# Placing the joined 32-row inverses on the diagonal of the 64-row ones: by two DMA transfers per item in place of two ScalarE copies

## The chip, the cores and the metric

The kernel runs on 8 cores of one Trainium2 chip. The time is the device time of the slowest core in microseconds, over several executions of the same program. The cores share no data: each computes one half of one of four sequences, so all run the same instructions on different inputs.

## What is computed

One block of a model for 4 sequences of 1024 tokens with 256 channels: a layer norm with a modulation by a condition, a gated delta-rule attention, a gated residual, a second layer norm, a SiLU-gated feed-forward part and a second gated residual. The attention is nearly all of the time. Cut to what matters:

```
mixed = silu(causal_conv1d(h @ W_qkv))          # 16 key heads, 32 value heads, 128 channels each
q, k = l2norm(query) / sqrt(128), l2norm(key)
for t in tokens:                                 # per value head, state is 128 x 128
    state = state * exp(g_t)
    delta = beta_t * (v_t - k_t @ state)
    state = state + outer(k_t, delta)
    out_t = q_t @ state
out = (rmsnorm(out) * gamma * sigmoid(z)) @ W_out
```

The recurrence is done in chunks of 128 tokens. Within a chunk the deltas solve a triangular system, so each chunk of each value head needs the inverse of a 128 x 128 unit triangular matrix.

## The kernel before

**Items.** A core has its sequence in two halves of 512 tokens: the first is only carried through for the state (a "prefix" item, even number), the second is its own (a "full" item, odd number). One item is one half of one key head: 4 chunks by 2 value heads, so 8 matrices ("units") of 128 x 128. There are 32 items, 0 to 31. Everything is float32.

**The inverse of an item** grows in steps. The DVE solves the 16-row diagonal blocks in 30 small steps (`solve_step`, L1565 and L1568). SyncE carries blocks through scratch memory in HBM for it: `blocks_out` (from `lt`), then `solved_back` (to `t16t`). On TensorE, `join16` and `make32` build inverses of 32 rows in the bank `J`. ScalarE copies them to `t32` (`joined32`, L887; partition 32b+i holds row i of block b, for all 8 units). From `t32` three things go on:
- `join32` on TensorE, which multiplies it by the coupling blocks (L2377);
- the DVE turns each 32 x 32 block (`turned32`, L1589), and SyncE's `diagonals_in` places the four turned blocks on the diagonal of the 128-row result `minv` with four transfers (L390). `make64` on TensorE (L2388) waits for all four (`mdiag`);
- `diagonal64` on ScalarE (L892) places the first two blocks on the diagonal of the 64-row tile `t64`, 64 x 8 x 64 numbers, which `join64` on TensorE (L2401) reads. Its lower left block comes from the DVE (`lower64`).

After `join64`, `make128` (L2409) and one ScalarE copy the item's inverse stands, and the recurrence over its four chunks runs: `key_product`, `w_rows`, `state_product`, and for full items the output (`query_product`, `output_product`, `z_row`, `to_value_channels`, `project_out`).

**Order.** Each engine has its own program, written by hand: a `head`, a `slot` that is repeated (one prefix and one full item in each of several stages of progress, `p, f` the newest, `f3` the oldest), and a `tail` written out for items 25 to 31. Engines wait for each other by semaphores alone and run in their written order. SyncE issues nearly all DMA transfers, in one queue; an issue whose condition is not met holds all behind it. In a slot it does, by turns, for a full and a prefix item: load of the weights `wc`, `solved_back`, load of the decay rows into `gm` (`load_rows`, L345), `diagonals_in`, `blocks_out`. In the tail, `load_rows(i31)` and `load_wc(i29)` stand directly ahead of `diagonals_in(i28)`.

Of the kernel before, what the change touches and what calls it, by code (L numbers as in the profile page):

```python
# [27 lines left out]
ACT = mybir.ActivationFunctionType  # L28
# [17 lines left out]
BL = 32  # L46
# [95 lines left out]
def adaln_block(nc, x, has_prefix, w_qkv, w_ba_in, w_c, conv_in, dt_bias, a_log, gamma, w_gu, w_down, cond, w_mod, out):  # L142
    ctx = ExitStack()

    def sb(name, shape, dt=F32):
        return ctx.enter_context(nc.sbuf_tensor(name, shape, dt))

    def sem(name):
        return ctx.enter_context(nc.semaphore(name))

    def need(eng, sem, value):

        if value > 0:
            eng.wait_ge(sem, value)

    with ctx:
# [67 lines left out]
        t32 = sb("t32", [P, NU, BL])  # L224
# [5 lines left out]
        t64, q2s = t64_q2[0:64, :, :], t64_q2  # L230
# [56 lines left out]
        S = {n: sem(n) for n in names.split()}  # L287
# [18 lines left out]
        i0, i1, i2, i23, i24, i25, i26, i27, i28, i29, i30, i31 = (Item(n) for n in (0, 1, 2, 23, 24, 25, 26, 27, 28, 29, 30, 31))  # L306

        def unit(h, c):
            return h * NC + c
# [9 lines left out]
        def _(sp):  # L319
# [28 lines left out]
            def diagonal(b):  # L348
                return slice(b * BL, (b + 1) * BL)
# [34 lines left out]
            def diagonals_in(v):  # L384

                n = v.n
                sp.wait_ge(S["t32_turned"], n + 1)
                need(sp, S["w_done"], (n - 1) * NC)
                for b in range(NBL):
                    sp.dma_start(minv[v.p][diagonal(b), :, diagonal(b)], turned[diagonal(b), :, :]).then_inc(S["mdiag"], 16)  # L390
# [6 lines left out]
            def slot(p, f, p1, f1, p2, f2, p3, f3, f4):  # L397

                if f3 is not None:
                    load_wc(f3)  # L400
                    solved_back(f3)
                if f2 is not None and f2.n + 1 < ITEMS:
                    load_rows(Item(f2.n + 1))
                if f3 is not None:
                    diagonals_in(f3)
                if f2 is not None:
                    blocks_out(f2)
                if p2 is not None:
# [359 lines left out]
        def _(act):  # L768
# [74 lines left out]
            def tanh(a, i):  # L843
                act.activation(th[:, i, :], cv[:, i, :], ACT.Tanh, scale=0.5)._wait_ge(S["conv_tap"], a.tap(i, 3)).then_inc(S["th_ready"], 1)  # L844
# [21 lines left out]
            def q_square(s, c):  # L866

                need(act, S["ssq_eps"], s.f)
                act.activation(squares_q[:, c, :], PB[0][:, c * P:(c + 1) * P], ACT.Square, scale=float(P) ** 0.5,
                               accum_out=sums[:, c:c + 1])._wait_ge(S["qt_done"], s.f + 1).then_inc(S["ssq_ready"], 1)  # L870
# [10 lines left out]
            def blocks_of(bank, rows=slice(0, P)):  # L881
                return bank[rows, 0:NU * BL].rearrange("p (u i) -> p u i", u=NU)

            def joined32(d):
                need(act, S["q1_done"], d.n)
                need(act, S["t32_turned"], d.n)
                act.activation(t32[:, :, :], blocks_of(J), ACT.Copy)._wait_ge(S["t32_done"], d.n + 1).then_inc(S["t32_ready"], 1)  # L887

            def diagonal64(d, b):
                need(act, S["q2_done"], d.n)  # L890
                blk = slice(b * BL, (b + 1) * BL)
                act.activation(t64[blk, :, blk], t32[blk, :, :], ACT.Copy)._wait_ge(S["t32_ready"], d.n + 1).then_inc(S["t64_diag"], 1)  # L892

            def coupling32(d):
                need(act, S["m12_done"], d.n)
                act.activation(q1s[:, :, :], blocks_of(J), ACT.Copy)._wait_ge(S["q1_done"], d.n + 1).then_inc(S["q1_ready"], 1)

            def joined64(d, b):
                lo, mid = 64 * b, 64 * b + BL
                act.activation(minv[d.p][lo:mid, :, mid:mid + BL], blocks_of(J, slice(lo, mid)), ACT.Copy  # L900
                               )._wait_ge(S["m12_done"], d.n + 1).then_inc(S["m12_ready"], 1)
# [15 lines left out]
            def decayed_q(c, j):  # L917

                act.wait_ge(S["scq_ready"], c.f * 2 + 2)
                need(act, S["o_ready"], c.f * NC + j)  # L920
                for h in range(2):
                    e = EGQ + h * NC + j
                    act.activation(tmpq[:, h, :], Q[:, h * P:(h + 1) * P], ACT.Copy, scale=sca[c.r][:, e:e + 1]
                                   )._wait_ge(S["qs_done"], c.f * NC + j + 1).then_inc(S["tq_ready"], 1)
# [11 lines left out]
            def values(c, j):  # L936

                need(act, S["pu_done"], c.f * NC + j)
                act.activation(us[:, :, :], X[:, 2 * P:4 * P].rearrange("p (h i) -> p h i", h=2), ACT.Copy
                               )._wait_ge(S["w_done"], c.n * NC + j + 1).then_inc(S["u_ready"], 1)  # L940

            def o_square(c, j, h):

                need(act, S["gt_ready"], c.f * NU + 2 * (j - 1))
                act.activation(squares_o[:, j % 2, h, :], ob[:, j % 2, h * P:(h + 1) * P], ACT.Square,  # L945
                               accum_out=ssq[:, j % 2, h:h + 1])._wait_ge(S["o_ready"], c.f * NC + j + 1).then_inc(S["sq_acc"], 1)

            def flush(c, j):

                need(act, S["y_done"], c.f * NC + j)  # L950
                act.activation(got[:, :, :], V[:, 0:2 * P].rearrange("p (h i) -> p h i", h=2), ACT.Copy,  # L951
                               scale=gamma_c[:, 0:1])._wait_ge(S["gtr_done"], c.f * NC + j + 1).then_inc(S["got_ready"], 1)

            def slot(p, f, p1, f1, p2, f2, p3, f3, f4):
# [15 lines left out]
                if p is not None:  # L970
                    raw_rows(p, 1)
                if f2 is not None:
                    diagonal64(f2, 0)
                    for e in range(0, 2):
                        joined64(f2, e)
                    diagonal64(f2, 1)
                if p2 is not None:
                    rest_values(p2, 3)
                if p is not None:
# [37 lines left out]
                if p1 is not None:  # L1017
                    joined32(p1)
# [5 lines left out]
                    v_rows(p, 1, 2, 4)  # L1024
                if f2 is not None:
                    o_square(f2, 1, 0)
                if p1 is not None:
                    diagonal64(p1, 0)
                if f2 is not None:
                    o_square(f2, 1, 1)  # L1030
                if p1 is not None:
                    diagonal64(p1, 1)
                if f is not None:
                    raw_rows(f, 0)
                if f2 is not None:
# [66 lines left out]
                if f1 is not None:  # L1102
                    joined32(f1)
# [5 lines left out]

            def tail():  # L1110

                for e in range(0, 2):
                    diagonal64(i27, e)
                flush(i25, 2)
                rest_values(i26, 2)
                decay(i30, 0, 0, 2)
# [41 lines left out]
                raw_rows(i31, 0)  # L1158
                first_tap(i31, 0)
                coupling32(i28)  # L1160
                diagonal64(i28, 0)
                values(i27, 2)
                rest_values(i27, 2)
                o_square(i27, 1, 0)
                decayed_q(i27, 2)
                raw_rows(i31, 1)
                o_square(i27, 1, 1)
                diagonal64(i28, 1)
                joined64(i28, 0)
                first_tap(i31, 1)  # L1170
                gates(i27, 1)
# [29 lines left out]
                q_square(i31, 0)  # L1201
                coupling32(i29)
                tanh(i31, 2)
                diagonal64(i29, 0)
                for e in range(0, 2):
                    joined64(i29, e)
                diagonal64(i29, 1)
                q_square(i31, 1)
                flush(i27, 2)
                rest_values(i28, 3)  # L1210
# [11 lines left out]
                values(i29, 1)  # L1222
                v_rows(i31, 0, 0, 2)
                o_square(i29, 0, 0)
                diagonal64(i30, 0)
                decayed_q(i29, 1)
                o_square(i29, 0, 1)
                diagonal64(i30, 1)
                tanh(i31, 3)
                gates(i29, 1)  # L1230
                values(i29, 2)
# [16 lines left out]
                rest_values(i30, 1)  # L1248
                joined32(i31)
                o_square(i29, 3, 1)  # L1250
                diagonal64(i31, 0)
                flush(i29, 1)
                rest_values(i30, 2)
                v_rows(i31, 0, 2, 4)
                coupling32(i31)
                diagonal64(i31, 1)
                flush(i29, 2)
                for e in range(0, 2):
                    joined64(i31, e)
# [909 lines left out]
        def _(pe):  # L2169
# [222 lines left out]
            def join64(d, h):  # L2392

                n = d.n
                if h == 0:
                    pe.wait_ge(S["t21_ready"], n + 1)
                    pe.wait_ge(S["t64_diag"], n * 2 + 2)
                    pe.wait_ge(S["m12_ready"], n * 2 + 2)
                for c in range(NC):
                    u = unit(h, c)  # L2400
                    last = mm(J[64:P, u * 64:(u + 1) * 64], lt[d.l][0:64, u, 64:P], t64[:, u, :], start=True, stop=True)  # L2401
                if h == 1:
                    last.then_inc(S["q2_done"], 1)
# [580 lines left out]
```

## Time and profile before

| what | us |
|---|---|
| runs: median of 3 (lowest to highest) | 979.62 (976.84 to 1025.11) |
| profiled execution: span of the slowest core, core 0 | 974.8 |
| the 8 cores' spans | 961.2 to 974.8 |
| busy, core 0: TensorE / DVE / ScalarE / GpSimd | 915.6 / 816.9 / 749.6 / 384.3 |

The profiled execution is told by its span, from the first to the last instruction; the runs are timed as a whole, and the fastest of them is 2.0 us above the span. Rows of the trace are of core 0 where no core is named, with times in microseconds from the start of the span. A row of the chain of waits is time in which that instruction, and nothing else, held up the end.

### The profile page before, as it was taken

How to read it: one execution, taken by the hardware profiler on the slowest of the kernel's cores; microseconds unless marked ns; L12 is line 12 of the kernel's file. 1: busy time of each engine (PE TensorE's matmuls, PEld its weight loads, DVE VectorE, ACT ScalarE, POOL GpSimd, SP SyncE). 2: the span in 40 equal slices, each digit the busy share in tenths (PEclk: the TensorE clock that was granted, in tenths of full speed). 3: DMA queues.
4: the chain of work that ended last, by engine and by line, in shares of the span. 5: the costliest groups of instructions: out<-in, count | busy, mean ns of one | idle time of the engine just before them, and what ended most of it. 6: DMA issues, size and time to landing. Idle time of an engine off the chain costs nothing.

```text
span 974.8 us, 33102 instructions; the slowest of 8 cores (961.2 to 974.8 us)
## 1 busy us (share of the span) xinstructions
PE 915.6 (94%) x10804; PEld 679.1 (70%) x10804; DVE 816.9 (84%) x2420; ACT 749.6 (77%) x2372; POOL 384.3 (39%) x636
## 2 busy tenths in 40 slices
PE   5867989999999999999999999999999999998898
PEld 4544667776677777777777777677777777676687
DVE  4687989999899999999999999799989899884352
ACT  2666878898878888888989888788888898865420
POOL 2121234444344535354444444343534452524400
PEclk9867999999999999999999999999999999999999
DMA  5123232323223141423232323224132322223200
GB/s 167 49 60 91 64 84 64 87 63 87 45 68 88 41 110 43 103 53 86 65 85 65 87 66 88 45 40 116 40 106 50 84 62 49 58 29 102 88 0 22
DMA packets 185176, 68.20 MB, mean 70 GB/s; under 512 B 172816, under 2 KB 173328, under 8 KB 184752
## 3 DMA queue, kind: packets, MB, share of 16 engines
q1 hardware_dynamic: 183712, 65.31, 28.1%
q8 instruction: 89, 1.46, 0.6%
q10 hardware_dynamic: 1296, 0.79, 0.3%
q14 instruction: 79, 0.65, 0.3%
HBM read 54.79 MB, written 7.08 MB: 63 GB/s over the span
## 4 chain that ended last, share of the span: by engine, by line
PE 75%; DVE 8%; issue 6%; ACT 6%; DMA 3%; POOL 1%; SPq 0%; DVEq 0%; ACTq 0%; POOLq 0%
PE pb L2269 17%; PE x_ L2445 6%; PE v_ L2327 5%; PE y L2343 5%; PE x_ L2420 5%; PE x_ L2457 4%; PE pb L2292 4%; PE pb L2315 3%; PE q_ L2465 3%; PE j_ L2409 3%; PE q_ L2430 2%; PE j_ L2401 2%; PE j_ L2367 2%; PE j_ L2356 2%; DVE cv_th L1496 2%
## 5 line engine op out<-in xcount | busy, mean ns | idle before, releaser
L1496 DVE SCALAR_TENSOR_TENSOR cv_th<-raw,conv_par,cv_th 128x512 f32<-128x512 f32 x336 | 249.4, 747 | 23.0 <-ACT cv_th L832 21.6
L2269 PE MATMUL pb<-ht,wa 128*128 128x512 f32 (+1 forms) x512 | 241.9, 576 | 3.7 <-ACT vs L878 2.5
L1568 DVE TENSOR_TENSOR tinv<-tinv,solve_tmp 64x15 f32<-64x15 f32 (+7 forms) x480 | 115.2, 240 | 6.3
L2269 PEld LDWEIGHTS pb<-ht,wa 128*128 128x128 f32 x512 | 90.5, 198 | 41.4 <-issue 34.8
L1565 DVE TENSOR_TENSOR solve_tmp<-blocks,tinv 64x15 f32<-64x15 f32 (+7 forms) x480 | 111.3, 232 | 6.4
L933 ACT ACTIVATE us_end<-x_,sca 128x128 f32<-128x128 f32 x224 | 70.7, 371 | 44.2 <-PE x_ L2445 42.8
L828 ACT ACTIVATE raw<-pb 128x512 f32<-128x512 f32 x112 | 66.4, 592 | 29.5 <-PE pb L2269 28.7
L588 POOL TENSOR_TENSOR gt<-ob,sg 128x256 f32<-128x256 f32 x64 | 47.8, 746 | 103.9 <-PE v_ L2338 101.6
L840 ACT ACTIVATE dec<-gm,table 128x128 f32<-128x128 f32 x256 | 86.7, 402 | 2.5 <-POOL gm L540 1.4
L832 ACT ACTIVATE cv_th<-pb,conv_par 128x512 f32<-128x512 f32 x112 | 87.3, 779 | 0.5
L594 POOL TENSOR_SCALAR ssq<-ssq 128x2 f32<-128x2 f32 x64 | 26.2, 410 | 148.7 <-ACT squares_o L945 147.8
L1604 DVE SCALAR_TENSOR_TENSOR rn<-x_,table,vs 128x128 f32<-128x128 f32 x224 | 70.0, 342 | 13.1 <-PE x_ L2420 10.5
L2420 PE MATMUL x_<-states,kt 128*128 128x256 f32 x224 | 71.5, 401 | 9.0 <-POOL states L575 3.3
L878 ACT ACTIVATE vs<-pb,sca 128x128 f32<-128x128 f32 x256 | 73.2, 404 | 8.7 <-PE pb L2315 8.6
L2445 PEld LDWEIGHTS x_<-rn,minv 128*128 128x128 f32 x448 | 62.1, 191 | 24.3 <-DVE rn L1604 12.4
L1618 DVE SCALAR_TENSOR_TENSOR states<-states,table,x_ 128x128 f32<-128x128 f32 x192 | 57.5, 339 | 25.1 <-PE x_ L2457 23.5
L2445 PE MATMUL x_<-rn,minv 128*128 128x128 f32 x448 | 72.7, 285 | 2.2 <-DVE rn L1604 1.9
L2457 PE MATMUL x_<-us_end,ktok 128*128 128x256 f32 x224 | 71.6, 402 | 1.3 <-ACT us_end L933 0.7
L844 ACT ACTIVATE cv_th<-cv_th 128x512 f32<-128x512 f32 x112 | 71.8, 641 | 0.6 <-DVE cv_th L1496 0.5
L2343 PE MATMUL y<-wc,got 128*128 128x256 f32 x256 | 67.7, 387 | 1.2 <-ACT got L951 1.2
L2327 PE MATMUL v_<-wc,ht 128*128 128x256 f32 x256 | 67.1, 386 | 0.0
L596 POOL TENSOR_TENSOR rr<-ssq,minus_half 128x2 f32<-128x2 f32 x64 | 59.0, 922 | 5.3
(196 smaller groups left out, 2048.8 us busy)
## 6 DMA issues: line engine op xcount, KB each, us to landing
wa<-w_qkv SPq DMA_DIRECT2D x32, 512.0 KB, 5.3
gm<-g_scratch SPq DMA_DIRECT2D x32, 512.0 KB, 4.5
wc<-w_c SPq DMA_DIRECT2D x16, 512.0 KB, 3.9
l_scratch<-lt SPq DMA_DIRECT2D x128, 32.0 KB, 1.7
t16t<-t_scratch SPq DMA_DIRECT2D x32, 128.0 KB, 2.4
minv<-turned SPq DMA_DIRECT2D x128, 32.0 KB, 2.0
blocks<-l_scratch SPq DMA_DIRECT2D x64, 32.0 KB, 2.1
t_scratch<-tinv SPq DMA_DIRECT2D x64, 32.0 KB, 1.9
```

The lines of the kernel that those rows point to most:

```text
L832: act.activation(cv[:, i, :], PB[i % 2][:, :], ACT.Identity, bias=conv_par[:, a.k, i, 4:5], scale=conv_par[:, a.k, i, 0:1])._wait_ge(S["pr ...
L840: act.activation(dec[:, u, :], gm[:, u, :], ACT.Exp, bias=scalar_of(a, LOG_COL, c, h))._wait_ge(S["rows_masked"], a.n + 1).then_inc(S["d_r ...
L878: act.activation(vs[r][:, unit(h, c), :], PB[h][:, c * P:(c + 1) * P], ACT.Copy, scale=sca[r][:, NK + c:NK + c + 1])._wait_ge(S["v_tr"], n ...
L1496: dve.scalar_tensor_tensor(out=cv[:, i, :], in0=raw[:, i, TAIL - j:TAIL - j + TOK], scalar=conv_par[:, a.k, i, j:j + 1], in1=cv[:, i, :], ...
L1565: step = dve.tensor_tensor(prod, coef, row, ALU.mult)
L1568: step = dve.tensor_tensor(rest, rest, prod, ALU.add)
L2269: last = mm(PB[i % 2][:, 0:tokens.stop - tokens.start], wa[a.p][:, k, i * P:(i + 1) * P], ht[a.half][:, k, tokens], start=(k == 0), stop=( ...
L2327: last = mm(V[:, j % 2 * 2 * P:(j % 2 + 1) * 2 * P], ht[1][:, k, j * C:(j + 1) * C], wz[c.w][:, k, :], start=(k == 0), stop=(k == KD - 1))
L2343: last = mm(Y[j // 2][:, j % 2 * D:(j % 2 + 1) * D], got[:, h, :], wo[c.w][:, h, :], start=False, stop=False, skip_group_check=True)._wait ...
L2420: ks = mm(X[:, 0:2 * P], kt[c.r][:, j * C:(j + 1) * C], states[:, c.k, :], start=True, stop=True)
L2445: last = mm(X[:, (2 + h) * P:(3 + h) * P], minv[c.p][:, unit(h, j), :], right, start=True, stop=True)._wait_ge(*ready)
L2457: mm(X[:, 0:2 * P], ktok[c.r][:, j, :], us_end[:, :, :].rearrange("p h i -> p (h i)"), start=True, stop=True)._wait_ge(*ready).then_inc(S[ ...
```

## The change

`t64`'s two diagonal blocks are written by two transfers of SyncE's queue at the head of `diagonals_in`, from `t32`. `diagonal64` and all its calls in ScalarE's `slot` and `tail` are gone. Each transfer adds 16 to the semaphore `t64_diag`, so an item adds 32, not 2, and `join64` waits for that; `joined32` waits until the transfers of the item before have been read out of `t32`. The two waits that `diagonal64` had (`t32` written, `t64` free) are now SyncE's.

```
             def diagonals_in(v):
                 n = v.n
+                sp.wait_ge(S["t32_ready"], n + 1)
+                need(sp, S["q2_done"], n)
+                for b in range(2):
+                    sp.dma_start(t64[diagonal(b), :, diagonal(b)], t32[diagonal(b), :, :]).then_inc(S["t64_diag"], 16)
                 sp.wait_ge(S["t32_turned"], n + 1)
                 need(sp, S["w_done"], (n - 1) * NC)
                 for b in range(NBL):
...
             def joined32(d):
                 need(act, S["q1_done"], d.n)
                 need(act, S["t32_turned"], d.n)
+                need(act, S["t64_diag"], d.n * 32)
                 act.activation(t32[:, :, :], blocks_of(J), ACT.Copy)._wait_ge(S["t32_done"], d.n + 1).then_inc(S["t32_ready"], 1)
-
-            def diagonal64(d, b):
-                need(act, S["q2_done"], d.n)
-                blk = slice(b * BL, (b + 1) * BL)
-                act.activation(t64[blk, :, blk], t32[blk, :, :], ACT.Copy)._wait_ge(S["t32_ready"], d.n + 1).then_inc(S["t64_diag"], 1)
...
             def slot(p, f, p1, f1, p2, f2, p3, f3, f4):
...
                 if f2 is not None:
-                    diagonal64(f2, 0)
                     for e in range(0, 2):
                         joined64(f2, e)
-                    diagonal64(f2, 1)
...
-                if p1 is not None:
-                    diagonal64(p1, 0)
                 if f2 is not None:
                     o_square(f2, 1, 1)
-                if p1 is not None:
-                    diagonal64(p1, 1)
...
             def tail():
-                for e in range(0, 2):
-                    diagonal64(i27, e)
                 flush(i25, 2)
...
                     pe.wait_ge(S["t21_ready"], n + 1)
-                    pe.wait_ge(S["t64_diag"], n * 2 + 2)
+                    pe.wait_ge(S["t64_diag"], (n + 1) * 32)
                     pe.wait_ge(S["m12_ready"], n * 2 + 2)
```

The calls for items 28 to 31 in the tail go in the same way.

## Rows read from the trace of the kernel before

**Rows 1.** The page, chain that ended last: its shares by engine.
```profile
PE 75%; DVE 8%; issue 6%; ACT 6%; DMA 3%; POOL 1%; SPq 0%; DVEq 0%; ACTq 0%; POOLq 0%
```

**Rows 2.** Windows: length; busy us (count) PE, PEld, DVE, ACT, POOL; clock, DMA, GB/s.
```profile
408.10:460.13 52.03, 51.74 (x657) 38.50 (x657) 48.82 (x146) 45.37 (x147) 23.80 (x39) 1.00 0.31 73
...
830.00:930.00 100.00, 89.15 (x1091) 67.56 (x1090) 61.70 (x191) 61.09 (x200) 41.31 (x82) 1.00 0.25 66
```

**Rows 3.** TensorE's waits, whole span: waiter, releaser, total us, times, longest.
```profile
PE pb L2278 <- ACT cv_th L832: 3.2, 3, 2.0
...
PE j_ L2388 <- DMA minv<-turned: 0.8, 1, 0.8
...
PE j_ L2409 <- ACT t_q L904: 0.2, 1, 0.2
```

**Rows 4.** The removed copy, and the transfers of `turned` (durations min/median/max in ns).
```profile
L892 ACT ACTIVATE t_q<-t 32x256 f32<-32x256 f32 x64 | 26.1, 407 | 0.8
...
L390 SPq DMA_DIRECT2D minv<-turned x128: 597/610/1794, 87.5 to 894.0; - x128
...
DMA to landing us min/median/max: 1.9/2.0/4.7
```

**Rows 5.** SyncE's own waits, whole span, columns as in rows 3.
```profile
SPq L387 <- DVE turned L1589: 190.8, 31, 10.6
```

**Rows 6.** Item 17, timeline (start, duration); its transfers (ns), their landings.
```profile
532.27 0.39 ACT L887 ACTIVATE t<-j_ 128x256 f32<-128x256 f32 x1
...
539.52 0.69 PE L2388 MATMUL j_<-minv,q1s 32*32 32x32 f32 x32
...
L390 SPq DMA_DIRECT2D minv<-turned x4: 603/608/1069, 533.4 to 535.4; - x4
...
DMA to landing us min/median/max: 1.9/2.4/2.5
```

**Rows 7.** Item 7, the same.
```profile
278.69 0.69 PE L2388 MATMUL j_<-minv,q1s 32*32 32x32 f32 x32
...
L390 SPq DMA_DIRECT2D minv<-turned x4: 603/607/1617, 272.5 to 274.4; - x4
...
DMA to landing us min/median/max: 1.9/2.8/4.0
```

**Rows 8.** Item 28, timeline and landings; brackets hold idle time and what ended it.
```profile
826.72 0.34 SPq L345 DMA_DIRECT2D gm<-g_scratch  x1
827.15 0.84 SPq L395 DMA_DIRECT2D wc<-w_c  x1
828.15 2.57 SPq L390 DMA_DIRECT2D minv<-turned  x4
...
833.98 0.69 PE L2388 MATMUL j_<-minv,q1s 32*32 32x32 f32 x32 [0.84 <-DMA minv<-turned]
...
837.40 1.14 PE L2401 MATMUL j_<-t_q,lt 64*64 64x64 f32 x16
...
DMA to landing us min/median/max: 3.6/4.0/4.7
```

**Rows 9.** Core 3: items 28 and 29 on TensorE, and a window behind the wait.
```profile
827.67 0.69 PE L2388 MATMUL j_<-minv,q1s 32*32 32x32 f32 x32 [1.55 <-DMA minv<-turned]
...
832.76 1.14 PE L2401 MATMUL j_<-t_q,lt 64*64 64x64 f32 x16
...
851.83 0.69 PE L2388 MATMUL j_<-minv,q1s 32*32 32x32 f32 x32
...
829.20:832.00 2.80, 2.80 (x9) 2.31 (x9) 2.43 (x9) 1.98 (x4) 0.00 (x0) 0.50 0.24 23
```

**Rows 10.** Core 0, item 29, timeline; and a piece of the chain.
```profile
852.72 2.56 SPq L390 DMA_DIRECT2D minv<-turned  x4
...
857.43 0.69 PE L2388 MATMUL j_<-minv,q1s 32*32 32x32 f32 x32
...
858.97 0.27 ACT t_q L892
```

More of the change, by code:

```diff
@@ L386, in diagonals_in @@
                 n = v.n
+                sp.wait_ge(S["t32_ready"], n + 1)
+                need(sp, S["q2_done"], n)
+                for b in range(2):
+                    sp.dma_start(t64[diagonal(b), :, diagonal(b)], t32[diagonal(b), :, :]).then_inc(S["t64_diag"], 16)
                 sp.wait_ge(S["t32_turned"], n + 1)
@@ L886, in joined32 @@
                 need(act, S["t32_turned"], d.n)
+                need(act, S["t64_diag"], d.n * 32)
                 act.activation(t32[:, :, :], blocks_of(J), ACT.Copy)._wait_ge(S["t32_done"], d.n + 1).then_inc(S["t32_ready"], 1)
[L889 to L892, printed above, removed]
             def coupling32(d):
@@ L972, in slot @@
                 if f2 is not None:
-                    diagonal64(f2, 0)
                     for e in range(0, 2):
                         joined64(f2, e)
-                    diagonal64(f2, 1)
                 if p2 is not None:
@@ L1026, in slot @@
                     o_square(f2, 1, 0)
-                if p1 is not None:
-                    diagonal64(p1, 0)
                 if f2 is not None:
                     o_square(f2, 1, 1)
-                if p1 is not None:
-                    diagonal64(p1, 1)
                 if f is not None:
@@ L1110, in tail @@
             def tail():
-                for e in range(0, 2):
-                    diagonal64(i27, e)
                 flush(i25, 2)
@@ L1160, in tail @@
                 coupling32(i28)
-                diagonal64(i28, 0)
                 values(i27, 2)
@@ L1167, in tail @@
                 o_square(i27, 1, 1)
-                diagonal64(i28, 1)
                 joined64(i28, 0)
@@ L1203, in tail @@
                 tanh(i31, 2)
-                diagonal64(i29, 0)
                 for e in range(0, 2):
                     joined64(i29, e)
-                diagonal64(i29, 1)
                 q_square(i31, 1)
@@ L1224, in tail @@
                 o_square(i29, 0, 0)
-                diagonal64(i30, 0)
                 decayed_q(i29, 1)
                 o_square(i29, 0, 1)
-                diagonal64(i30, 1)
                 tanh(i31, 3)
@@ L1250, in tail @@
                 o_square(i29, 3, 1)
-                diagonal64(i31, 0)
                 flush(i29, 1)
@@ L1255, in tail @@
                 coupling32(i31)
-                diagonal64(i31, 1)
                 flush(i29, 2)
@@ L2396, in join64 @@
                     pe.wait_ge(S["t21_ready"], n + 1)
-                    pe.wait_ge(S["t64_diag"], n * 2 + 2)
+                    pe.wait_ge(S["t64_diag"], (n + 1) * 32)
                     pe.wait_ge(S["m12_ready"], n * 2 + 2)
```

## The prediction

> **What bounds the kernel now.** I read the chain of waits first, for the engine on which the end hangs: TensorE holds 75% of it, ScalarE 6%, DMA 3% [rows 1]. ScalarE is the engine that the change relieves, so the next question is where in the span TensorE has idle time at all. The windows view answers it by stage. In a middle stretch of one slot (a prefix and a full item), TensorE is busy 51.74 of 52.03 us at the full granted clock, and ScalarE 45.37; in the last hundred microseconds TensorE is busy 89.15 of 100 [rows 2]. So nothing that frees ScalarE can give back more than some 0.3 us a slot in the middle, and all that can be won or lost lies where TensorE waits: in the head, in the tail, or in a wait that the change makes.
>
> The waits view of TensorE says who ended its idle stretches. ScalarE stands behind 11 groups with 16 waits and 13.6 us in all, from 3.2 us down to 0.2; one wait on the transfers of `turned` stands beside them, 0.8 us [rows 3]. That last row is small, and it is the one that decides here: it shows a place in which the queue that gets the new work is already the last to arrive.
>
> **What is removed.** 64 ScalarE copies (two an item, 32 items) of 407 ns, 26.1 us of ScalarE's busy time [rows 4]. Off the critical path that is worth nothing. In the chain just one of them shows, with 0.27 us, in item 29 [rows 10]. I count -0.3 us. The bounds: zero, and one copy (0.41 us) off each of the 16 waits on ScalarE, 6.6 us.
>
> **What is added.** On SyncE's queue two transfers an item, of the same shape as the four `minv<-turned`: 32 partitions, 8 runs of 32 numbers in each. One such issue holds SyncE 610 ns and lands 2.0 us after it (median) [rows 4]. 64 of them are 39 us on SyncE. They also add two conditions to its wait: `t32_ready` and `q2_done` of the item before. The second is over by then, since `make32` of an item stands behind `join64` of the last one in TensorE's order. The first is what SyncE stands for anyhow: it waits 190.8 us for `turned`, 31 times, 6.2 us each [rows 5]. TensorE's wait for `t64_diag` costs nothing: `join64` comes after `make64`, which waits for transfers issued later. The wait of `joined32` for the last item's two transfers is over some 20 us before.
>
> **What is moved: the four transfers of `turned`**, now behind the two new ones. In a normal item SyncE is idle for some 0.75 us between the end of the `t32` copy (532.27 + 0.39 = 532.66) and the first issue (533.4) [rows 6]. The first new issue falls into that gap and most of the second doesn't: 2 x 0.61 = 1.22 us, less some 0.6 us of idle time, so the four go 0.6 us later. There the last one is issued at 535.4 and lands by 537.9 at the latest (2.5 us, the longest of that item); `make64` on TensorE starts at 539.52 [rows 6]. The cover is 1.6 us and 0.6 of it goes: cost nothing. The items of the other parity (even) have more. Queued behind these four are `blocks_out` and then `solved_back`, each with a wait on the DVE of its own into which 0.6 us go; and the 6.2 us that SyncE stands before the next item's four [rows 5] take up what is left.
>
> Three places have no such cover.
>
> 1. **Item 28, the first of the tail's tight ones.** SyncE comes to it late: the row load and a 512 KB weight load are issued at 826.72 and 827.15, after the `t32` copy, and the four transfers only then, from 828.15 on [rows 8]. There is no idle gap to hide in, and these four are already held up by the two loads in the DMA engines: 3.6 to 4.7 us to landing, not 2.0. TensorE waits 0.84 us for them [rows 8]. Two more in front cost at most their issue, 1.22 us. But the first lands at 828.15 + 4.7 = 832.85 and the last at 830.11 + 3.6 = 833.7: they drain at 0.9/3 = 0.3 us each, faster than they are issued. The last new issue would be at 831.3, to land at 833.3 if nothing held it, earlier than 833.7; so the drain decides and the delay is 2 x 0.3 = **+0.6 us** (ends 0.6 and 1.25).
>
> 2. **The clock behind this wait.** With 0.84 us of idle time the granted clock stays at full speed; with the delay the gap is 1.4 us. On core 3 the gap at the same place was 1.55 us, and behind it the granted clock was 0.50, so 1.2 GHz: `make64` to `join64` took 832.76 - 827.67 = 5.09 us there against 837.40 - 833.98 = 3.42 us on core 0. That is 1.67 us, of which some comes back: to `make64` of item 29 core 3 took 24.16 us and core 0 took 23.45 [rows 8, 9, 10]. My gap of 1.4 is nearest to the 1.55 with the fall, so I take the fall: **+0.7 us** (ends 0 and 1.7).
>
> 3. **Items 29 to 31 and item 7.** Item 29: last transfer issued at 854.7, landed at 856.7, `make64` at 857.43 [rows 10]; 0.7 us of cover against 0.6. Items 30 and 31 are alike. I take 0.2 us for the three (ends 0 and 1). In item 7 a landing of 4.0 us eats the cover: last issue at 274.4, landed at 278.4, `make64` at 278.69 [rows 7]. There and in its like I take 0.4 us (ends 0 and 2).
>
> **Sum** against the profiled execution: -0.3 + 0.6 + 0.7 + 0.2 + 0.4 = **+1.6 us**, a span of 974.8 + 1.6 = 976.4. The runs shown have a median of 979.6, 4.8 above that span, and a fastest of 976.8, 2.0 above it; on the median the sum gives **981.2 us**.
>
> Item 28 is also the place for a rule that speaks against the change. The rows show that a transfer's 2.0 us overlaps with its neighbours': four issued over 2.57 us in item 29 land within about 2 us of their issue each [rows 10]. The Trainium skill (DMA: Bandwidth & Descriptors, in its anatomy of one DMA) gives each DMA a fixed cost of about 2.0 us whatever its size. As a latency the trace agrees, with 2.0; charged one after the other it would make the delay 4.0 us per item, and the sum would be that of the third rival.
>
> **The rivals.**
> - *ScalarE's relief pays.* If TensorE's waits on ScalarE shorten by half of the bound, -3.3 us, and item 28 is made good: 976.3. For it: 13.6 us of such waits, half of them in the head, and 6% of the chain. Against it: in the chain the copies have 0.27 us, and most of the head's waits lie before the first of them. Chance 0.28.
> - *The odd items lose their cover.* If the landings behind the row load (4.0 us in item 7) become common once two more transfers stand in the queue, each of the 16 odd items loses some 0.3 to 0.8 us, and gaps on TensorE in the middle are never given back: +5 to +13, about 988. Against it: in item 17 the landing was 2.5 us at most. Chance 0.16.
> - *The transfers serve one by one*, the one that ends slower. Place: the four transfers of `turned` in all odd items. A delay of 4.0 us less 1.6 of cover is 2.4 us on TensorE, 16 times: +38, 1018 us. It decides (over 2%, 19.6 us) once the delay passes 1.6 + 19.6/16 = 2.8 us. Against it: issues every 0.61 us with a landing of 2.0 each. [...] Chance 0.04.
> - *ScalarE bounds after all*, and all 26.1 us come back: 953.5. TensorE's 51.74 of 52.03 excludes nearly all of it. Chance 0.02.
>
> **How the numbers follow.** The forecast (+0.5 to +3.5) has 0.50. Its own range is 980 to 983, and the runs of one kernel lie 2.8 us apart (976.8 and 979.6). The range 975 to 987 takes in the first rival and the lower half of the second; out are the rest of it and the two big ones, about 0.15. A change of under 2% can't be told from none by such a measurement: faster 0.02, within 2% 0.94, slower 0.04.
>
> **What would show it.** On the changed profile: 64 fewer rows of the copy and ScalarE busy near 723.5; the waits of SyncE for `turned` shrunk and a wait for the `t32` copy in their place; the four transfers of a middle item starting 1.3 to 1.4 us after the `t32` copy, not 0.75; TensorE's busy time per slot unchanged with 0.3 us idle; at `make64` of item 28 a wait of about 1.4 us on core 0 (0.6 more than before on every core), and behind it a granted clock of one half on several cores. I am wrong if TensorE's wait for `turned` appears in many odd items, if item 28's wait grows by 1.2 rather than 0.6, or if the head shortens.

## The result, and the profile of the changed kernel

The changed kernel is slower: its time is 1.0096 times that of the kernel before, 95% interval [1.0052, 1.0141], so about +9.4 us on 979.85. Measured again later, beside other experiments, it was 1.0105 [1.0059, 1.0151]. (Its plain median of 6 runs, 999.62 us, is 2% higher because in some executions the cores of one die run at a lower granted clock; ratios leave out such runs, and means over cores leave out such dies, whose median clock is under 0.968.) The forecast was 981.2 with a range to 987; 979.85 x 1.0096 is 989.3. **The forecast was wrong**, and not by a stray term: it had the loss near 0.2%, and it is 1%.

The profiled execution has spans of 968.0 to 989.1 us (before: 961.2 to 974.8). The page of the slowest core, core 4, with busy time and share of each engine, the shares of the chain, and two DMA queues:

```profile
PE 920.7 (93%) x10804; PEld 683.7 (69%) x10804; DVE 817.8 (83%) x2420; ACT 727.8 (74%) x2308; POOL 387.5 (39%) x636
...
q1 hardware_dynamic: 201120, 67.41, 31.0%
q8 instruction: 89, 1.46, 0.6%
...
PE 72%; issue 7%; DVE 7%; DMA 6%; ACT 5%; SPq 2%; POOL 1%; DVEq 0%; POOLq 0%; ACTq 0%
```

The copies are gone: 64 instructions fewer and 727.8 us on ScalarE, not 749.6. In the chain DMA has risen from 3% to 6% and SyncE's queue from 0% to 2% [rows 1], while TensorE and ScalarE have fallen. The second DMA queue, q8, carries instructions, 89 loads of 16 KB; by their count, against 21,608 matmuls and weight loads, I take them for TensorE's. It will be needed.

TensorE's and SyncE's waits on core 4 (waiter, releaser, total us, times, longest):

```profile
PE j_ L2340 <- DVE t L1560: 7.1, 5, 3.0
PE j_ L2351 <- issue: 7.0, 5, 2.5
...
PE j_ L2372 <- DMA minv<-turned: 3.3, 2, 1.9
...
SPq L387 <- ACT t L892: 182.6, 31, 11.6
```

Lines have moved up by 16 or so: L2340 is `join16`, L2351 `make32`, L2372 `make64`, L892 the `t32` copy. The last row is what was foretold: SyncE now stands for the `t32` copy, 182.6 us, where it stood 190.8 for `turned` [rows 5]. The third row is the wait that [rows 3] had once with 0.8 us; it is there twice now.

**Where the time lies.** I cut every core's span at the starts of `make64` of items 0, 2, 26, 28, 30 and 31, and take the median of the 8 cores for each stage, in us (the stages of one core sum to its span, the medians nearly so):

| stage | before | after |
|---|---|---|
| start to item 0 | 97.3 | 96.3 |
| item 0 to 2 | 49.8 | 49.7 |
| item 2 to 26 | 628.8 | 632.7 |
| item 26 to 28 | 51.4 | 52.3 |
| item 28 to 30 | 43.0 | 45.7 |
| item 30 to 31 | 19.6 | 22.7 |
| item 31 to the end | 78.0 | 79.3 |

The last stage is left out: it is 78.0 to 78.1 on cores 4 to 7 as before, and 80.6 to 83.5 on cores 0 to 3, whose granted clock fell to 0.81 there for two or three stretches of 4 to 7 us, as on no core before. The 120 us from item 26 to 31 cost +6.7, of which 5.8 lie behind item 28, and the 630 us of the middle cost +3.9.

**Item 30** has what no core had before. Core 0 (start, duration; brackets hold idle time and what ended it):

```profile
870.51 1.25 SPq L390 DMA_DIRECT2D t_q<-t  x2
871.91 2.54 SPq L394 DMA_DIRECT2D minv<-turned  x4
877.25 0.69 PE L2372 MATMUL j_<-minv,q1s 32*32 32x32 f32 x32 [1.23 <-DMA minv<-turned]
```

and the landings of these four, with the DMA queues in the window from their last issue to the landing (873.8 to 877.1):

```profile
DMA to landing us min/median/max: 1.9/1.9/3.2
...
q8 instruction: 1, 0.02, 2.0%
```

All 8 cores wait there now, 1.23 to 1.69 us; before, none did. Three of them wait at item 31 too, where none did either: 0.89, 2.26 and 0.69 us on cores 2, 3 and 6. Core 3, item 31:

```profile
892.96 0.69 PE L2372 MATMUL j_<-minv,q1s 32*32 32x32 f32 x32 [2.26 <-DMA minv<-turned]
```

And behind item 30's wait the clock falls. Core 4, where the wait is 1.44 us, from `make64` of item 30 on (window: length, busy us (count) of PE, PEld, DVE, ACT, POOL, granted clock, DMA, GB/s):

```profile
886.96:901.10 14.14, 14.14 (x96) 11.77 (x96) 2.78 (x9) 5.14 (x16) 3.59 (x7) 0.52 0.23 51
901.10:911.07 9.97, 8.63 (x192) 6.25 (x191) 4.25 (x13) 3.96 (x14) 4.41 (x10) 1.00 0.19 30
```

The first 14.1 us run at a granted clock of one half (1.2 GHz), TensorE busy without a pause: 96 instructions where the next 10 us have 192. The stage to item 31 takes 24.1 us on this core; on core 0 of the kernel before it took 19.57 at the full clock:

```profile
877.31:896.88 19.57, 17.20 (x287) 12.92 (x286) 8.84 (x29) 10.03 (x34) 8.94 (x19) 1.00 0.21 46
```

### The profile page after: what moved, and what is told of

It is laid out like the page before. It is cut to its first block, busy times and chain, and to the rows that moved or that the text cites. A ratio compares the mean times of both kernels' runs of the same rounds, so it can differ in the third digit from the quotient of the medians.

```text
span 989.1 us, 33134 instructions; the slowest of 8 cores (968.0 to 989.1 us)
## 1 busy us (share of the span) xinstructions
PE 920.7 (93%) x10804; PEld 683.7 (69%) x10804; DVE 817.8 (83%) x2420; ACT 727.8 (74%) x2308; POOL 387.5 (39%) x636
## 3 DMA queue, kind: packets, MB, share of 16 engines
q8 instruction: 89, 1.46, 0.6%
## 4 chain that ended last, share of the span: by engine, by line
PE 72%; issue 7%; DVE 7%; DMA 6%; ACT 5%; SPq 2%; POOL 1%; DVEq 0%; POOLq 0%; ACTq 0%
PE pb L2253 16%; PE x_ L2429 6%; PE v_ L2311 5%; PE y L2327 5%; PE x_ L2404 5%; PE x_ L2441 4%; PE pb L2276 4%; PE pb L2299 3%; PE q_ L2449 3%; DMA t16t<-t_scratch 3%; PE j_ L2393 3%; PE q_ L2414 2%; PE j_ L2385 2%; PE j_ L2340 2%; PE j_ L2351 2%
## 5 line engine op out<-in xcount | busy, mean ns | idle before, releaser
L2253 PE MATMUL pb<-ht,wa 128*128 128x512 f32 (+1 forms) x512 | 238.6, 569 | 4.3 <-ACT vs L882 3.2
L1552 DVE TENSOR_TENSOR tinv<-tinv,solve_tmp 64x15 f32<-64x15 f32 (+7 forms) x480 | 117.3, 244 | 6.3
L933 ACT ACTIVATE us_end<-x_,sca 128x128 f32<-128x128 f32 x224 | 70.8, 372 | 51.4 <-PE x_ L2429 50.3
L598 POOL TENSOR_SCALAR ssq<-ssq 128x2 f32<-128x2 f32 x64 | 28.4, 444 | 148.8 <-ACT squares_o L945 148.0
L1588 DVE SCALAR_TENSOR_TENSOR rn<-x_,table,vs 128x128 f32<-128x128 f32 x224 | 70.0, 342 | 12.8 <-PE x_ L2404 10.3
L1522 DVE SCALAR_TENSOR_TENSOR lt<-kkm,nrk,dec 128x256 f32<-128x256 f32 x128 | 63.1, 504 | 0.2
```

The source lines that it names most:

```text
L1552: step = dve.tensor_tensor(rest, rest, prod, ALU.add)
L2253: last = mm(PB[i % 2][:, 0:tokens.stop - tokens.start], wa[a.p][:, k, i * P:(i + 1) * P], ht[a.half][:, k, tokens], start=(k == 0), stop=( ...
```

## The experiments

Ratios are to the kernel before, from runs on the same chip, with 95% intervals; they go by the slowest core. Beside them stands a second measure that uses all cores: their mean span, less that of the kernel before, with its standard error. "Ahead" and "behind" say where the new transfers stand to the four of `turned`.

| kernel | ratio | mean core, us |
|---|---|---|
| tail back on ScalarE | 1.0057 [1.0024, 1.0090] | +2.1 ± 1.1 |
| tail only by queue | 1.0107 [1.0041, 1.0173] | +4.7 ± 1.6 |
| all items, behind | 1.0029 [0.9978, 1.0079] | +3.1 ± 1.3 |
| relief alone | 0.9967 [0.9936, 0.9999] | -2.8 ± 1.1 |
| transfers and copies | 1.0075 [1.0025, 1.0125] | +4.3 ± 1.4 |
| item 30 only | 0.9985 [0.9895, 1.0075] | -0.3 ± 1.0 |
| copies by GpSimd | none / 1.0045 [1.0004, 1.0085] | -2.3 ± 2.0 / +3.3 ± 1.1 |
| GpSimd's queue | 0.9976 [0.9913, 1.0038] | +0.6 ± 1.4 |
| the change again | 1.0105 [1.0059, 1.0151] | +8.5 ± 0.9 |
| the change with cover | 1.0031 [0.9996, 1.0066] | +4.8 ± 1.0 |
| items 0 to 27, behind | 1.0002 [0.9960, 1.0043] | +2.6 ± 0.9 |

"By queue" means the two new transfers in place of the two copies. Waits named are TensorE's at `make64`; stages are medians of the 8 cores in one profile. The second measure isn't firm in every row: a small shift of the cut at 0.968 moves "item 30 only" between -0.3 and +2.4, "transfers and copies" between +4.3 and +6.2, the first run of the copies by GpSimd between -2.3 and -0.1, and the others by 0.7 or less.

**Items 0 to 27 by queue, 28 to 31 by ScalarE, and the reverse.**

```
+BY_QUEUE = frozenset(range(28))        # the other one: range(28, 32)
+                if n in BY_QUEUE:       # diagonals_in: wait for t32, two transfers
...
+                if d.n in BY_QUEUE:     # diagonal64: nothing to copy
+                    return
```

> Items 0 to 27 by the queue as in the changed kernel, items 28 to 31 by ScalarE's copies as before. Theory T (the loss is in the tail: the waits for the transfers of turned at make64 of items 28 and 30, and the half clock behind them): ratio to the kernel before 0.998 to 1.002, no wait over 0.9 us at make64 of item 30. Rival M (the extra transfers hold up loads in the middle, for which TensorE stands in make32 and the like): 1.005 to 1.009, with the tail as before. Rival C (the stalls in the middle are chance of an execution): 0.998 to 1.004, with such stalls on other cores in each profile.

> Items 0 to 27 by ScalarE's copies as before, items 28 to 31 by the queue. Theory T: ratio 1.006 to 1.010, waits at make64 of items 28 and 30 of 1.2 us or more on most cores and a half clock behind item 30's. Rival M: 1.001 to 1.003.

With the tail back on ScalarE there is no wait at item 30, and the stages are 43.4 and 19.6 us as before, but the ratio is 1.0057, in the range of rival M and not of theory T. With the tail alone by queue: 1.0107, waits of 1.06 to 1.64 us at item 30 on all cores and 0.78 to 2.56 at item 28, stages 45.4 and 21.8. Core 0, item 30, with the tail back:

```profile
881.60 2.68 SPq L401 DMA_DIRECT2D minv<-turned  x4
886.56 0.69 PE L2403 MATMUL j_<-minv,q1s 32*32 32x32 f32 x32
```

No bracket stands behind `make64`. So the wait comes with the tail's own transfers. But the loss isn't the tail's alone. By the mean of the cores the tail costs 4.7 us and the rest 2.1, and in these 2.1 most of ScalarE's relief is already set off.

**The new transfers behind the four of `turned`, all items.**

```
                 for b in range(NBL):
                     sp.dma_start(minv[v.p][...], turned[...]).then_inc(S["mdiag"], 16)
+                for b in range(2):
+                    sp.dma_start(t64[...], t32[...]).then_inc(S["t64_diag"], 16)
```

> All items by the queue, but the two new transfers issued behind the four of turned, not ahead of them. The transfers of turned go back to their old times, the blocks of the next item go 1.2 to 1.4 us later. Theory T: ratio 0.998 to 1.002, make64 of item 30 waits for nothing and item 28 as long as before (0.1 to 1.6 us); join64, which comes 2 to 3.4 us after make64, may wait up to 1 us in the tail. Rival M: still 1.005 to 1.009, as the traffic is the same.

The ratio falls to 1.0029, with an interval that takes in the ranges of both theories. Core 0, item 30:

```profile
868.34 2.79 SPq L396 DMA_DIRECT2D minv<-turned  x4
871.29 1.25 SPq L401 DMA_DIRECT2D t_q<-t  x2
...
873.35 0.69 PE L2403 MATMUL j_<-minv,q1s 32*32 32x32 f32 x32
```

The four start 0.61 us after the `t32` copy again, and `make64` has no wait (on one core of 8 it has one, 1.17 us). The order of the six transfers decides over the wait at `make64`, not their number. On three cores `join64` of item 31 waits 0.6 us for the new ones, now the last.

**Neither copies nor transfers.**

```
             def diagonal64(d, b):
+                return
-                    pe.wait_ge(S["t64_diag"], n * 2 + 2)
```

> Neither the copies nor the transfers: the two diagonal blocks of the 64-row tile keep their zeros, and join64 does not wait for them; this part of the inverse is left out. It shows what ScalarE's relief alone is worth. By the prediction's term (0.3 us) 0.998 to 1.001; by the first rival's half of the bound (3.3 us) 0.996 to 0.997.

0.9967: relief of ScalarE is worth 0.3%, some 3 us, without any transfer (by the interval 0.1 to 6.3 us, by the mean of the cores 2.8 ± 1.1). I had allowed 0.3. In the profile 1.6 us of it lie in the tail: the stages from item 28 to 30 and to 31 take 42.2 and 18.8 us, where they took 43.0 and 19.6. This kernel also leaves out `join64`'s wait for the copies, so it bounds what the changed kernel, which waits for the transfers, can get back.

**Only item 30 by queue.**

```
+BY_QUEUE = frozenset((30,))
```

> Only item 30 takes its diagonal by SyncE's two transfers; all other items keep the ScalarE copies. Theory T (the tail's new wait): in item 30 the four transfers of turned start about 0.9 us later, land behind a 16 KB load of instructions, TensorE waits 1.1 to 1.7 us for them at make64 of item 30 on all cores and falls to half clock behind it on several; ratio 1.003 to 1.005 (3 to 5 us). Rival (given back): the wait is there, but the 30 us behind it take it up; ratio 0.999 to 1.001.

All cores wait, 0.90 to 1.72 us, and the stage to item 31 takes a median of 22.3 us against 19.6. Core 4:

```profile
863.38 0.78 PE L2403 MATMUL j_<-minv,q1s 32*32 32x32 f32 x32 [1.53 <-DMA minv<-turned]
```

One item's two transfers are enough for wait and slow clock. The total doesn't show it: the interval of the ratio is wider than the effect looked for, and the mean of the cores lies between -0.3 and +2.4. So the rival (given back) isn't excluded, and I leave the price of this single item open.

**The transfers without the relief.**

```
+                for b in range(2):
+                    sp.dma_start(spare[diagonal(b), :, :], t32[diagonal(b), :, :]).then_inc(S["spare_in"], 16)
```

> The ScalarE copies stay, and SyncE also issues the two transfers per item, at the same place as in the changed kernel, but into a spare tile that nothing reads. If cost of the transfers and relief of ScalarE add up (relief measured 0.9967, change 1.0096), this is 1.011 to 1.015, with the waits at items 28 and 30 as in the changed kernel. Rival: the relieved ScalarE itself causes part of the loss (it starts other work earlier), so that with the copies kept the transfers cost less: 1.003 to 1.009.

1.0075, with waits at item 30 on all cores (1.23 to 1.68 us). Costs and relief should have summed to 1.011 or more; the point estimate lies under that and within the rival's range, though the interval reaches up to it. So it isn't shown that the changed kernel gets the relief at all: beside the transfers, the kernel with the copies is no slower than the one without. In the middle this kernel had less idle time than the changed one, which led to the last four runs.

**The copies by GpSimd, and the transfers by GpSimd's queue.** Both at places where GpSimd stood idle behind the `t32` copy.

```
+            def diagonal64(d):
+                pool.wait_ge(S["t32_ready"], d.n + 1)
...
+                    pool.tensor_copy(t64[blk, :, blk], t32[blk, :, :]).then_inc(S["t64_diag"], 1)
...
+                    pool.dma_start(t64[blk, :, blk], t32[blk, :, :]).then_inc(S["t64_diag"], 16)   # the other one
```

> The two copies per item are made by GpSimd (places chosen where it stood idle behind the t32 copy), none by ScalarE and no transfer is added. Theory R (relief is worth 0.3%, GpSimd has the room: 39% busy, each copy some 0.6 us): 0.995 to 0.999, no wait at items 28 and 30 beyond that of before. Rival: GpSimd and DVE get in each other's way or the copies delay the norms that GpSimd makes for ScalarE and TensorE: 1.000 to 1.006.

> The two transfers per item are issued by GpSimd, in its own queue, at the places of the last kernel; SyncE's queue is as before. Theory Q (the loss is the place in SyncE's queue, ahead of the transfers of turned and all behind them): no wait at item 30, item 28 as before, middle as without transfers; 0.996 to 0.999. Rival D (the extra transfers cost by their traffic, whoever issues them): the middle keeps its loss, 1.002 to 1.007. Third: GpSimd is held for a microsecond and more by each issue and delays its norms, visible as TensorE waits for gt.

> The kernel whose copies are made by GpSimd, once more, for its size: relief alone gave 0.9967, its one profile spans 958 to 971 us on the 8 cores where the kernel before had 961 to 975. Expected 0.995 to 0.999 if the relief is real; 1.000 to 1.002 if that profile was luck.

By GpSimd's queue: 0.9976, no wait at item 30 on 7 of 8 cores. With the same traffic the loss is gone once SyncE's queue doesn't carry it; whether the relief is there is open (0.9967 would be all of it, but the mean of the cores is +0.6 ± 1.4). Its stage from item 30 to 31 is 22.0 us all the same, not 19.6: six cores have a gap of 0.7 to 1.4 us at `make32` in it and 3.4 to 6.8 us at half clock. So the slow clock stands behind idle time at another place as well. The copies by GpSimd looked good in their first profile (spans 958.4 to 970.6), with too few runs for a ratio; measured again they gave 1.0045, against what I expected. This is no version to keep. GpSimd took 566 ns a copy, and the DVE's busy time, a mean of the 8 cores, was 821.5 and 821.9 us in these two profiles, against 815.5 before and 814.6 to 815.3 in the changed kernel. The group of GpSimd's copies on core 0:

```profile
L545 POOL COPY t_q<-t 32x256 f32<-32x256 f32 x64 | 36.2, 566 | 16.7 <-ACT t L909 12.6
```

**The changed kernel again, and with cover for the waits.** Only TensorE's order in the tail is touched:

```
+                z_row(i27, 3)
+                output_product(i27, 2)
                 make64(i28)
-                z_row(i27, 3)
                 key_product(i27, 3)
-                output_product(i27, 2)
...
+                output_product(i29, 2)
+                project_out(i27, 3)
                 make64(i30)
-                output_product(i29, 2)
                 to_value_channels(i29, 0)
                 key_product(i29, 3)
+                query_product(i29, 3)
                 for e in range(0, 2):
                     join64(i30, e)
...
```

> The changed kernel itself once more, beside the three others, so that the loss of 1.0096 gets a second measurement against the same runs of the kernel before. If tail (about +5 us) and middle (about +2 net of the relief) are what the earlier experiments gave, the ratio is 1.006 to 1.010. If the first measurement was high by chance in the middle, 1.004 to 1.006.

> The changed kernel with TensorE's order in the tail rearranged so that ready work stands ahead of the two waits: z_row(i27, 3) and output_product(i27, 2), 1.4 us, ahead of make64(i28); output_product(i29, 2) and project_out(i27, 3), 1.4 us, ahead of make64(i30). Theory T (the wait at make64 is the loss, and it is short of cover by 1.2 to 1.9 us): waits at items 28 and 30 fall to 0 to 0.5 us, no half clock behind item 30, the stage from item 28 to 31 shortens from 68.4 to 63 to 65 us; 4 to 5 us below the changed kernel, ratio 1.001 to 1.005. Rival (it only moves): the time comes back as waits of TensorE at join64, w_rows or v_rows of the same items; stage 66 to 69, ratio as the changed kernel.

The change again: 1.0105. With cover: 1.0031. Core 2 of the latter, item 30:

```profile
875.71 1.03 PE L2327 MATMUL y<-wc,got 128*128 128x256 f32 x4
876.67 0.69 PE L2372 MATMUL j_<-minv,q1s 32*32 32x32 f32 x32
...
879.00 0.67 PE L2414 MATMUL q_<-states,qt 128*128 128x256 f32 x2 [0.84 <-DVE ob L1611]
```

`project_out` stands where the wait was. The last transfer lands as late as ever there (3.35 us after its issue), and nobody waits at item 30 on any core; at item 28 the waits are 0 to 0.93 us. The 0.84 us before the query product are the price of my crude order; the clock stays up all the same on this core, and three others have 3.4 us at half clock. Stages: 44.9 and 19.5 us; item 28 to 31 sums to 64.4, against 66.8 in the second run of the change and 68.4 in the first. By the ratios the whole gained 7 us on the changed kernel, by the mean of the cores 3.7, where 4 to 5 were foretold; the stages of the two profiles show 2.4 of it.

**Items 0 to 27 by queue, the new transfers behind the four.**

> Items 0 to 27 by SyncE's queue, the new transfers behind the four of turned and not ahead of them; items 28 to 31 by ScalarE's copies. With the new ones ahead this gave 1.0057. Theory Q (the loss of the middle is the place in the queue ahead of the four of turned): 0.996 to 1.001. Rival D (it is the two more issues, which delay blocks_out and solved_back, or the traffic, in either place): 1.003 to 1.006, with TensorE waiting for the late solved blocks at join16 (1.5 to 2 us per core in the middle, 0.5 before).

1.0002, where the same items with the new ones ahead gave 1.0057. By the slowest core the place in the queue would matter in the middle as in the tail. But the mean of the cores has +2.6 here and +2.1 there, no difference, so **I can't call that shown**. The wait for solved blocks that the rival foretold does show, at item 1 alone, and not by much: 0.96 us per core, against 0.06 to 0.72 in the kernels whose middle is as before.

**Is the idle time at `make32` chance?** In the middle, TensorE stands at `make32` for nothing that a semaphore shows. Core 4 of the changed kernel, item 20:

```profile
618.59 0.26 PE L2351 MATMUL j_<-q0s,t16t 32*32 32x32 f32 x8 [1.47 <-issue]
```

Such gaps come at the same items in all kernels (2, 8, 12, 16, 20, rarely another), inside the run of 64 small matmuls, and end 2.2 to 3.8 us, at the median 2.5, after the start of one of the 16 KB loads of q8. Summed over items 2 to 26, a mean per core, they come to 2.1 us before and 4.2 after. The four last runs repeat two kernels once and one twice, with a profile each:

> The kernel with the copies kept and two extra transfers per item ahead of those of turned, for a second profile of TensorE's idle time at make32 in items 2 to 26. The first gave 1.7 us per core; the four profiles with the transfers ahead and the copies gone gave 4.0 to 4.7; the others 0.8 to 3.2. Theory Q (place in SyncE's queue alone): 3.8 or more, the first was luck. Theory QR (the place together with the relieved ScalarE): under 3.3 again.

> The same kernel, a third profile: Q: 3.8 us or more at make32; QR: under 3.3.

> Items 0 to 27 by the queue with the new transfers behind those of turned, a second profile. The first gave 3.2 us at make32. If the place ahead matters: under 3.5 again. If any transfer in place of the copies does it: 3.8 or more.

> Items 0 to 27 by the queue with the new transfers ahead, items 28 to 31 by ScalarE, a second profile. The first gave 4.0 us at make32. If the raised idle time is a property of the change: 3.8 or more again. If it is chance: anywhere from 0.8 to 4.7.

All profiles together, one number each, in us:

| middle by SyncE's queue | copies on ScalarE | idle at `make32` |
|---|---|---|
| ahead of the four | none | 4.2, 4.7, 4.2, 4.0, 3.8 |
| ahead of the four | kept | 1.7, 2.6, 3.5 |
| behind the four | none | 2.2, 3.2, 3.5 |
| no | any | 2.1, 2.5, 2.5, 2.6, 2.4, 0.8, 2.7 |

The first row is the change, the change again, the one with cover, and the tail back twice; the last is before, tail only, item 30 only, relief, GpSimd's queue, and GpSimd's copies twice. The five of the first row lie above all thirteen others. So it goes with the change, with about 2 us against the last row. Of the four runs the first and the third fell as the theories of place and relief together would have them (2.6; 3.5, at the bound), the second between both (3.5), and the fourth as a property of the change (3.8). Neither the place nor the relief alone gives the whole. Why the gaps grow isn't settled.

## Why the prediction was wrong, step by step

- **What bounds the kernel: held, but not the 0.3 us.** TensorE stays at 93%, and the loss lies in its waits and its clock. "Some 0.3 us a slot" was read from one slot; over the 13 slots from 147.9 to 830 us TensorE of core 0 idles 10.3 us before the change, 0.8 a slot and up to 2.3.
- **"I count -0.3 us" for ScalarE: too small by itself.** Measured alone: 0.9967, about -3 us, by an interval that just reaches 0.3. The number lies inside my bounds (0 to 6.6), near the first rival's -3.3, which I gave 0.28. I read one copy in one core's chain and made it the whole; the chain follows one path, and 16 waits of others stood beside it. If the changed kernel has the relief too, its gross loss is some 11 to 12 us.
- **The shift, "so the four go 0.6 us later": failed in size.** In item 17 the four start 1.53 us after the `t32` copy now, not 0.77 [rows 6]:

```profile
529.98 0.39 ACT L892 ACTIVATE t<-j_ 128x256 f32<-128x256 f32 x1
530.50 1.25 SPq L390 DMA_DIRECT2D t_q<-t  x2
531.90 3.07 SPq L394 DMA_DIRECT2D minv<-turned  x4
```

  The two issues are 1.25 us long and take 1.40 to the next one, and the idle gap ahead of the first isn't all usable: it starts 0.13 us after the copy's end. That makes 0.8 us in odd items and 0.9 in even ones, where the gap was 0.61 before. The third rival is out: the six transfers of item 29 land 1.92 to 1.96 us after their issue each, as the four did.
- **"Cost nothing" in the middle: held for the wait I looked at, failed for the sum.** With `make64` at 537.27 and the landing at 536.33 the cover of item 17 is still 0.9 us; one single wait on `turned` appeared in the middle of all 8 cores (1.20 us, item 7 of core 5; two, on core 2, in the second run). That is 0.15 us on the mean, where I had taken 0.4 for item 7 and its like. So the second rival's mechanism wasn't it. What I passed by were the others in the queue. The stage from item 2 to 26 is 3.9 us longer. `make32` accounts for 1.4 of it (item 2's gaps lie ahead of the stage), and half-clock time in it (20.5 us summed over the 8 cores, 3.4 before) for up to 1.1 more. One profile isn't firm here: the kernel with the tail only by queue, whose middle is as before, has 631.6 us, and the one with the tail back 630.0 and 634.3 in its two profiles. I wrote that the 6.2 us in which SyncE stands take up the delay of what is queued behind; that wasn't checked item by item.
- **Item 28, "+0.6": held on the mean, not on every core.** The waits went from .84 .84 .29 1.55 .11 1.13 .86 1.01 to .56 1.49 1.95 1.94 1.86 1.80 .87 1.83 (cores 0 to 7): +0.71 on the mean, from -0.3 to +1.75, and +0.42 on the mean in the second run. "About 1.4 us on core 0", the core for which the term was worked out, was wrong, so the mean agrees in part by luck:

```profile
825.79 1.25 SPq L390 DMA_DIRECT2D t_q<-t  x2
827.20 2.54 SPq L394 DMA_DIRECT2D minv<-turned  x4
...
831.33 0.69 PE L2372 MATMUL j_<-minv,q1s 32*32 32x32 f32 x32 [0.56 <-DMA minv<-turned]
```

  The last landing is 1.96 us after its issue here, and 3.6 before [rows 8]: the drain behind the two loads, on which my 0.6 rested, was over by then. On the other cores it wasn't.
- **"+0.7" for the clock behind it: held, as far as it can be told.** On the mean of the cores the stage from item 28 to 30 grew by 2.3 us; 1.4 of that is the wait at item 30, and TensorE's busy time grew by 0.9, with 2.6 us at half clock a core and not 0.9. In the second run of the change the busy time grew by 0.2.
- **"I take 0.2 us for the three" (items 29 to 31): this is the step that failed most.** Item 29 did hold (about 0.1 us). Of items 30 and 31 I wrote "alike". Before, the last landing of item 30 was 0.99 us ahead of `make64`, and `make64` starts some 0.25 us after a landing, so about 0.75 was free. The last issue moved from 2.62 to 3.46 us after the copy, 0.84 later; that alone would have made a wait of 0.1. The last landing came 3.15 us after its issue instead of 1.95, another 1.2: together 1.3, and 1.23 was measured. On all 8 cores the last one now takes 3.15 to 3.64 us, where it took 1.95 to 1.99. At item 31 three cores wait 0.69 to 2.26 us, where none did.
- **The clock behind item 30** wasn't in the sum at all: 13.7 us at half speed on cores 1, 4 and 7, 10.2 on core 6, and 0 to 3.4 on the other four, where gaps at `make32` or the wait at item 31 stand in the stage too. Its median grew by 3.1 us, and on the mean of the cores TensorE's busy time in it by 2.3 (20.0, not 17.7). So an idle time of 1.4 us cost more in what followed than in itself, on the mean; core 5, with 1.53 us, lost next to nothing.

**What the last transfer meets.** Between its issue and its landing a 16 KB load of TensorE's instructions starts (the q8 row above); in the kernel before, the window from the last issue to the landing (874.3 to 876.4) holds only

```profile
q1 hardware_dynamic: 816, 0.10, 31.6%
```

The load follows just behind. It keeps its place in TensorE's program and doesn't move with the transfers. In the kernel with the new ones behind, it is the new ones that land late, 2.9 us after the last issue, and the four of `turned` in 1.95. That the load is what holds the transfer fits in size (it takes 0.9 to 1.6 us on one DMA engine) and in every profile but that of GpSimd's queue, which I leave aside: on 65 cores the load starts 0.6 to 1.7 us after the last issue of item 30, which lands after 2.9 to 3.7 us; on the other 71 it starts 1.5 us after it or later, and the landing takes 1.95 to 2.0. One of the 65 is the one core that waits with the new transfers behind. No run moved the load by itself, so the cause is argued, not shown. The Trainium skill (Runtime: NRT & Kernel Launch, Instruction fetch mechanics) says that an engine's instructions are refilled in 16 KiB blocks by a DMA queue of its own, and calls the cost of crossing a block mostly hidden. The size agrees with the trace, 1.46 MB in 89 loads. If the loads are what holds the transfer here and TensorE at `make32`, the cost isn't hidden in this kernel: 1.2 us and about 2 us.

**The sum against what was measured.** Predicted: -0.3, 0.6, 0.7, 0.2, 0.4. Measured, by the stages: item 26 to 28 +0.9; 28 to 30 +2.7; 30 to 31 +3.1; middle +3.9 net; and relief by itself -3. The wait at item 30 and what brings it are shown by runs from four sides: tail back, item 30 alone, the other order, cover. What it costs in all is less firm: the tail alone gives +4.7 ± 1.6 of the change's +8.5 ± 0.9 by the mean of the cores, and all of it by the ratio. For the middle that leaves +2.1 and +2.6 (± 1), with whatever relief there is in them; about half of it is found in the stages, and which of the instructions behind the transfers makes it is open.

## What to carry to other kernels

Before putting transfers ahead of others in a queue, list for every consumer of what is behind them the slack from landing to use, item by item, in the written-out tail most of all; take no item for "alike" that wasn't looked at, and take the landing time as able to grow: here by 1.2 to 1.7 us. A wait of TensorE of about 1.4 us is to be priced with the slow clock that can stand behind it (here 2.3 us on the mean, 0 to 5.5 by core). If transfers must be added, put them behind the urgent ones, or give TensorE ready work ahead of the wait: either took back about half of the loss or more here (ratios 1.0029 and 1.0031). Neither beat the kernel before, and of all the kernels tried here only the one that left the work out was shown to.

## What the runs showed of the hardware

- The granted clock stayed at one half (1.2 GHz) for 13.7 us behind a wait of 1.44 us though TensorE was busy throughout; behind item 28, after a wait of 1.86 us, it was 3.4 us on the same core, and behind item 30 of core 5, after 1.53 us, 3.4 too.
- Two issues of a transfer of 32 partitions hold a queue 1.25 us, and 1.40 to the next issue, whose wait was over before.
- TensorE has gaps of up to 3.7 us inside runs of small matmuls, nearly always at the same items, which end 2.2 to 3.8 us after the start of a 16 KB instruction load.
- A transfer of 32 partitions landed 2.9 to 3.7 us after its issue, not 2.0, where such a load started 0.6 to 1.7 us behind it.
- 64 copies of 566 ns on GpSimd came with 6 us more busy time on the DVE (821.5 and 821.9, not 815.5), with the same 2420 DVE instructions.
